# A three-layer decoder block: the values' product in three fp32r passes instead of one fp32 product

### Which function is being tuned?

```python
x = layernorm(x + attention(x))        # D = 256, 16 heads of 128, 4 groups of keys and values
x = layernorm(x + retention(x, ctx))
x = layernorm(x + experts(x))

# the attention
Q = (x @ Wq + bq).reshape(b, s, KV, G, DH)
K = (x @ Wk + bk).reshape(b, s, KV, DH)
V = (x @ Wv + bv).reshape(b, s, KV, DH)
attn = softmax(einsum("bqkgd,bpkd->bkgqp", Q, K) / sqrt(DH))
out = einsum("bkgqp,bpkd->bqkgd", attn, V).reshape(b, s, H * DH) @ Wo + bo
```

### Which lines change?

Wv and yT get a rounded and a remaining part each, and the values' product becomes three fp32r passes. ScalarE writes yT's rounded part from PSUM, and VectorE writes its remainder from PSUM. The rounded part of the turned probabilities moves from VectorE to ScalarE, where it stands behind the copies of the unit before. ScalarE rounds Wv ahead of unit 0, and GpSimd makes Wv's remainders in units 0 and 1. The output weights' parts are made one unit later, and the load of ctxT, whose place yT's remainder takes, waits for the first four quarters of the values. From batch 8 on VectorE's remainder waits for the last scores.

```diff
-            Wo, ctxT = place(before, "Wo", H * D), place(before, "ctxT", B * D)
+            Wo = place(before, "Wo", H * D)
+            with ExitStack() as once:
+                yT0_lo = place(once, "yT0_lo", DK * H * P, F32R)
+            ctxT = place(before, "ctxT", B * D)
             with ExitStack() as once:
...
-        yT = [sb("yT0", DK * H * P), Wq]
+        with ExitStack() as once:
+            yT0_hi = place(once, "yT0_hi", DK * H * P, F32R)
+        yT0 = sb("yT0", DK * H * P)
...
+        yT_hi = [[t[:, k * H * P:(k + 1) * H * P] for k in range(DK)] for t in (yT0_hi, Wq_lo)]
+        yT_lo = [[yT0_lo[:, k * H * P:(k + 1) * H * P] for k in range(DK)], [xT_r[:, 0:H * P], q_second[0]]]
+        Wv_hi, Wv_lo = [xoT_r, x2_r], [x2T_r, WkT_hi[:, 0:KV * DH]]
         bq, bv, bo = sb("bq", H), sb("bv", KV), sb("bo", D)
...
-        def mix_dst(b):
-
-            dst = yT[b // BT][:, :].rearrange("p (k h t) -> p k h t", k=DK, h=H)
-            return (dst[:, :, :, b % BT * OWN:(b % BT + 1) * OWN],
-                    mix_bank[b % PAIR][:, :].rearrange("p (k h s) -> p k h s", k=DK, h=H))
+        def of_batch(t, b):
+
+            return t.rearrange("p (h t) -> p h t", t=P)[:, :, b % BT * OWN:(b % BT + 1) * OWN]
+
+        def mixed(b, k):
+
+            return mix_bank[b % PAIR][:, k.start * D:k.stop * D].rearrange("p (h s) -> p h s", s=OWN)
 
...
-            sp.dma_start(ctxT[:, :], a["ctxT"]).then_inc(ctxT_in, 16)
...
+            sp.wait_ge(o_ready, KV)
+            sp.dma_start(ctxT[:, :], a["ctxT"]).then_inc(ctxT_in, 16)
             sp.wait_ge(y_ready, B)
             sp.dma_start(ctx_all[:, :], a["ctx"]).then_inc(ctx_in, 16)
...
                 pool.tensor_tensor(p3, p3, each, ALU.mult).then_inc(prob_ready, 1)
                 if u + 2 < UNITS:
                     inputs_lo(u + 2)
-                if u >= 2:
-                    out_weights_hi(u - 2)
-            for n in range(UNITS - 2, 2 * KV):
+                if u < DK:
+                    pool.wait_ge(wv_hi_ready, u + 1)
+                    pool.tensor_tensor(Wv_lo[u][:, :], Wv[:, u * KV * DH:(u + 1) * KV * DH], Wv_hi[u][:, :], ALU.subtract
+                                       ).then_inc(wv_lo_ready, 1)
+                if u >= 3:
+                    out_weights_hi(u - 3)
...
                 for bi in range(PAIR):
                     b = PAIR * u + bi
                     if u:
-                        pe.wait_ge(y_out, b - PAIR + 1)
+                        pe.wait_ge(y_lo_out, b - PAIR + 1)
                     for k in range(DK):
                         mm = product(mix_bank[bi][:, k * D:(k + 1) * D], parts(x_hi, x_lo, b * D + k * P, P),
                                      parts(PT_hi[u % 2], PT_lo[u % 2], bi * D, D), True, True)
...
             def values(n):
                 i, j = n // KV, n % KV
                 if n == 0:
-                    pe.wait_ge(wv_in, 16)
+                    pe.wait_ge(wv_lo_ready, DK)
                 if j == 0:
-                    pe.wait_ge(y_out, (i + 1) * BT)
+                    pe.wait_ge(y_lo_out, (i + 1) * BT)
                 if n >= 2:
                     pe.wait_ge(o_out, n - 1)
                 for k in range(DK):
-                    at = (k * H + j * G) * P
-                    mm = pe.matmul(o_bank[n % 2][:, :], Wv[:, k * KV * DH + j * DH:k * KV * DH + (j + 1) * DH],
-                                   yT[i][:, at:at + G * P], start=k == 0, stop=k == DK - 1)
+                    heads = slice(j * G * P, (j + 1) * G * P)
+                    mm = product(o_bank[n % 2][:, :], parts(Wv_hi[k], Wv_lo[k], j * DH, DH),
+                                 (yT_hi[i][k][:, heads], yT_lo[i][k][:, heads]), k == 0, k == DK - 1)
                 mm.then_inc(o_ready, 1)
 
             def out_project(n):
...
             def take_mixed(u):
                 for b in range(PAIR * u, PAIR * (u + 1)):
                     act.wait_ge(y_ready, b + 1)
-                    dst, src = mix_dst(b)
                     for k in range(DK):
-                        ins = act.activation(dst[:, k], src[:, k], ACT.Copy)
-                    ins.then_inc(y_out, 1)
+                        ins = act.activation(of_batch(yT_hi[b // BT][k], b), mixed(b, slice(k, k + 1)), ACT.Copy)
+                    ins.then_inc(y_hi_out, 1)
+
+            def value_weights_hi(k):
+                act.wait_ge(wv_in, 16)
+                act.activation(Wv_hi[k][:, :], Wv[:, k * KV * DH:(k + 1) * KV * DH], ACT.Copy).then_inc(wv_hi_ready, 1)
 
             def values_hi(n):
                 act.wait_ge(o_ready, n + 1)
...
             inputs_hi(2)
             act.wait_ge(gram_ready, 1)
             act.activation(gram[:, :], gram_bank[:, 0:XH * HD], ACT.Copy).then_inc(gram_out, 1)
+            for k in range(DK):
+                value_weights_hi(k)
             for u in range(UNITS):
                 if u:
                     take_mixed(u - 1)
+                act.wait_ge(pt_ready, u + 1)
+                act.activation(PT_hi[u % 2][:, :], turn_bank[:, :], ACT.Copy).then_inc(pt_hi_ready, 1)
                 if u + 2 < UNITS:
                     exps(u + 2)
                 if u == 1:
...
                     dve.wait_ge(prob_ready, u - 1)
                 dve.reciprocal(share[u % 2][:, :], mass[u % 2][:, :]).then_inc(share_ready, 1)
 
+            def take_mixed(u):
+
+                if u == UNITS // 2:
+                    dve.wait_ge(score_ready, UNITS)
+                for b in range(PAIR * u, PAIR * (u + 1)):
+                    dve.wait_ge(y_hi_out, b + 1)
+                    if b < BT:
+                        dve.tensor_tensor(of_batch(yT0_lo[:, :], b), mixed(b, slice(0, DK)), of_batch(yT0_hi[:, :], b),
+                                          ALU.subtract).then_inc(y_lo_out, 1)
+                    else:
+                        for k in range(DK):
+                            ins = dve.tensor_tensor(of_batch(yT_lo[1][k], b), mixed(b, slice(k, k + 1)), of_batch(yT_hi[1][k], b),
+                                                    ALU.subtract)
+                        ins.then_inc(y_lo_out, 1)
+
             def take_turned(u):
-                dve.wait_ge(pt_ready, u + 1)
-                if u >= 2:
-                    dve.wait_ge(y_ready, PAIR * (u - 1))
-                dve.tensor_copy(PT_hi[u % 2][:, :], turn_bank[:, :]).then_inc(pt_hi_ready, 1)
+                if u:
+                    take_mixed(u - 1)
                 if 0 < u < UNITS - 1:
                     shares_of(u + 1)
                 dve.wait_ge(pt_hi_ready, u + 1)
...
                 take_turned(u)
                 if u + 2 < UNITS:
                     maxima(u + 2)
-                if u >= 2:
+                if u >= 3:
+                    out_weights_lo(u - 3)
+                if u == UNITS - 1:
                     out_weights_lo(u - 2)
                 part = u - UNITS // 2
                 if part >= 0:
                     take_values(part)
+            take_mixed(UNITS - 1)
             for n in range(UNITS - 2, 2 * KV):
                 out_weights_lo(n)
             take_values(KV)
```

More of the change, by code:

```diff
@@ L125, in program @@
         with ExitStack() as once:
-            Wo_hi = []
+            Wo_hi, q_second = [], []
             for k in range(DK):
                 Wo_hi.append(place(once, f"Wo_hi{k}", H * D // 2, F32R))
-                place(once, f"q_second{k}", H * D // 2)
+                q_second.append(place(once, f"q_second{k}", H * D // 2, F32R)[:, :])
         qp = sb("qp", DK * H * TOK)
@@ L144, in program @@
         cross_w, route_w = sb("cross_w", XCOLS), sb("route_w", RCOLS)
+        with ExitStack() as once:
+            xoT_r = place(once, "xoT_r", DK * TOK, F32R)
         xoT, xo = sb("xoT", DK * TOK), sb("xo", TILES * D)
-        x1, x2, x2T = sb("x1", TILES * D), sb("x2", TILES * D), sb("x2T", DK * TOK)
+        x1 = sb("x1", TILES * D)
+        with ExitStack() as once:
+            x2_r, x2T_r = place(once, "x2_r", TILES * D, F32R), place(once, "x2T_r", DK * TOK, F32R)
+        x2, x2T = sb("x2", TILES * D), sb("x2T", DK * TOK)
+        yT_hi = [[t[:, k * H * P:(k + 1) * H * P] for k in range(DK)] for t in (yT0_hi, Wq_lo)]
+        yT_lo = [[yT0_lo[:, k * H * P:(k + 1) * H * P] for k in range(DK)], [xT_r[:, 0:H * P], q_second[0]]]
+        Wv_hi, Wv_lo = [xoT_r, x2_r], [x2T_r, WkT_hi[:, 0:KV * DH]]
         bq, bv, bo = sb("bq", H), sb("bv", KV), sb("bo", D)
@@ L190, in program @@
         slot = [xT[:, 0:WCOLS], x_all[:, 0:WCOLS], qp[:, 0:WCOLS], qp[:, WCOLS:2 * WCOLS]]
-        spread = [yT[0][:, f * TOK:(f + 1) * TOK] for f in range(F)]
+        spread = [yT0[:, f * TOK:(f + 1) * TOK] for f in range(F)]
         at = F * TOK
-        xe = [yT[0][:, at + n * DK * TOK:at + (n + 1) * DK * TOK] for n in range(2)]
+        xe = [yT0[:, at + n * DK * TOK:at + (n + 1) * DK * TOK] for n in range(2)]
         at += 2 * DK * TOK
-        low, silu = yT[0][:, at:at + TOK], yT[0][:, at + TOK:at + 3 * TOK]
```

(10 more changed lines are left out.)

### What does the profiler show before the change?

One profiled execution on the slowest core, in us unless ns is written; L12 is line 12 of the kernel. 1 busy time (PEld: TensorE's weight loads), 2 busy tenths in 40 slices (PEclk: granted clock), 3 DMA queues, 4 the chain that ended last, 5 costly groups with the idle time before them and its releaser, 6 DMA issues. The chain is left out here.

```text
span 202.2 us, 3397 instructions; the slowest of 8 cores (187.7 to 202.2 us)
## 1 busy us (share of the span) xinstructions
PE 189.5 (94%) x1212; PEld 162.9 (81%) x1212; DVE 119.4 (59%) x276; ACT 94.4 (47%) x253; POOL 90.8 (45%) x83
## 2 busy tenths in 40 slices
PE   7899999699999999999989999979899999999990
PEld 6789989699997777776867678768698898989870
DVE  0186564336666554342142855364689999899865
ACT  3175563826856522343226113160577565585341
POOL 0043040535784248100009999900187877876000
PEclk9998888768888888888888888876888888999997
DMA  5999999788100000290389930002265674400001
GB/s 126 250 287 366 289 302 395 202 284 296 50 0 3 0 0 0 100 308 29 89 225 310 365 128 2 0 27 93 77 185 170 219 236 134 182 0 0 0 5 52
DMA packets 9297, 29.25 MB, mean 145 GB/s; under 512 B 2112, under 2 KB 3904, under 8 KB 7744
## 3 DMA queue, kind: packets, MB, share of 16 engines
q1 hardware_dynamic: 9280, 29.03, 45.7%
HBM read 28.69 MB, written 0.33 MB: 144 GB/s over the span
## 5 line engine op out<-in xcount | busy, mean ns | idle before, releaser
L484 POOL TENSOR_TENSOR w_lo<-qp,w_hi 128x512 fp32r<-128x512 f32 (+1 forms) x12 | 15.1, 1275 | 18.5 <-ACT w_hi L1080 18.5
L491 PE MATMUL bank<-xe_hi,w_hi 128*128 128x256 f32 x64 | 19.9, 310 | 0.1
L555 PE MATMUL bank<-xT,qp 128*128 128x128 f32 x128 | 19.7, 322 | 0.0
L555 PEld LDWEIGHTS bank<-xT,qp 128*128 128x128 f32 x128 | 19.0, 236 | 0.1
L434 POOL TENSOR_TENSOR probs<-probs,share 128x512 f32<-128x512 f32 x8 | 8.3, 1040 | 24.0 <-DVE share L1180 24.0
L953 ACT ACTIVATE probs<-bank,bias 128x128 f32<-128x128 f32 x32 | 11.3, 365 | 16.6 <-DVE bias L1174 16.6
L492 PE MATMUL bank<-xe_lo,w_hi 128*128 128x256 f32 x64 | 19.0, 296 | 0.0
L493 PE MATMUL bank<-xe_hi,w_lo 128*128 128x256 f32 x64 | 18.9, 296 | 0.0
L419 POOL TENSOR_TENSOR x_lo<-x_all,x_hi 128x512 fp32r<-128x512 f32 x8 | 10.2, 1276 | 11.0 <-ACT x_hi L922 11.0
L491 PEld LDWEIGHTS bank<-xe_hi,w_hi 128*128 128x128 f32 x64 | 13.3, 208 | 1.5 <-issue 1.5
L1195 DVE SCALAR_TENSOR_TENSOR OT_lo<-bank,bv,OT_hi 128x512 fp32r<-128x512 f32 x8 | 6.0, 751 | 14.1 <-ACT OT_hi L970 14.1
(11 more groups left out here) (228 smaller groups left out, 591.7 us busy)
## 6 DMA issues: line engine op xcount, KB each, us to landing
qp<-in_expert_w SPq DMA_DIRECT2D x4, 1024.0 KB, 9.9
Wq<-in_expert_scale SPq DMA_DIRECT2D x8, 320.0 KB, 7.8
Wq<-in_Wq SPq DMA_DIRECT2D x8, 256.0 KB, 7.0
xT<-in_xT SPq DMA_DIRECT2D x4, 512.0 KB, 13.5
x_all<-in_x SPq DMA_DIRECT2D x4, 512.0 KB, 14.6
Wo<-in_Wo SPq DMA_DIRECT2D x1, 2048.0 KB, 14.9
ctxT<-in_ctxT SPq DMA_DIRECT2D x1, 2048.0 KB, 23.5
ctx_all<-in_ctx SPq DMA_DIRECT2D x1, 2048.0 KB, 11.0
```

The source lines that it names most:

```text
L484: pool.tensor_tensor(w_lo[f % SPLITS][:, first:last], w[:, first:last], w_hi[f % SPLITS][:, first:last], ALU.subtract).then_inc(w_lo_pool, 1)
L491: pe.matmul(out, w_parts[0], x_parts[0], start=start, stop=False)
L555: mm = pe.matmul(score_bank[u % 2][:, col:col + S], qp[:, at:at + P], xT[:, b * D + k * P:b * D + (k + 1) * P], start=k == 0, stop=k == DK ...
```

### What were the times without the change?

| what | value |
|---|---|
| time, median of 2 runs | 205.11 us (203.77 to 206.45) |
| profiled execution, its time | 204.05 us |
| profiled execution, span of its slowest core (core 6) | 202.2 us |
| spans of the 8 cores | 187.7 to 202.2 us |
| mean granted TensorE clock, core 6 (core 2) | 0.835 (0.987) |
| busy on core 6: TensorE, VectorE, ScalarE, GpSimd | 189.5, 119.4, 94.4, 90.8 us |
| 44 to 60 us: TensorE, VectorE, ScalarE busy of 16.0 us | 16.0, 9.84, 11.34 us |
| 60 to 82 us: TensorE, VectorE, ScalarE busy of 22.0 us | 22.0, 11.77, 9.86 us |
| 82 to 104 us: TensorE, VectorE, ScalarE busy of 22.0 us | 21.77, 8.23, 6.31 us |
| granted TensorE clock of core 6, 44 to 104 us | 0.81 |

### What happened to the run time?

The edit cost 2.1% of the run time.

The changed kernel takes 208.82 us (median of 11 runs, 207.7 to 211.21), the kernel before 204.46 us (median of 10 runs, 203.41 to 207.15). The ratio is 1.0211 with a 95% interval of 1.016 to 1.0263: slower, by about 4.4 us; whether by more than 2% stays open. The prediction was 206.0 us in a range of 201.5 to 210.5 us.

A forecast was written before the change was run, and what follows sets the result against it. The prediction took TensorE to bound the attention on the slowest core. It set 4.4 us saved against about 5.3 us lost, net 0.9 us longer: 206.0 us, range 201.5 to 210.5 us.

The forecast's parts named there:

- The saving: TensorE's values product: six fp32r passes cost 1.58 us against 2.13, saving 0.55 us a quarter, 4.4 us over 8 quarters.
- The loop: VectorE and ScalarE: late PT_lo delays the next maximum, exponentials and copies; delay carried on; about 5.3 us lost in all.
- Its closing step: Unit 2: PT_hi on ScalarE stands behind the yT copies; PT_lo and mix wait, starting about 53.4 us instead of 51.65.
- 1, 1.8 and 1 us: Losses claimed for units 1, 2 and 3; unit 2 the worst, since ScalarE also rounds x there.
- Units 4 to 6: Unit 5 loses 1 us, as its remainders wait for the last scores and hold PT_lo; no loss listed for 4 and 6.
- the forecast's way to a clearly slower kernel: Loop over ScalarE and VectorE also paces units 4 and 5, eating the saving: about 210 us; slower by over 2%: 0.20.
- Wv's roundings: Roundings of Wv ahead of unit 0, claimed to cost 0.5 us.
- From unit 6 on: No exponentials are left from unit 6 on, so the values' saving is kept there.
- ctxT landed in time: ctxT, loaded later, should still land before its use near 101 us.

### Why was the prediction right in direction and short in size?

The main cause of the slowdown: with yT's remainders on VectorE, the chain of PT_lo, next maximum, bias, exponentials, copies of yT, remainders and next PT_lo became a closed loop of 5.87 us (6.83 us where ScalarE also rounds x), and units 1 to 4 went at its pace instead of TensorE's 4.3 to 4.5 us (6.0 with a quarter of the values). Up to mix 4 this cost 6.4 us at the granted clock of 0.81, net of a first saving. That it is the loop and not TensorE is shown by the same kernel at full clock: 5.91, 6.84 and 5.89 us for stretches that took 5.91, 6.83 and 5.87 us at 0.81.

Of each turn, 1.0 us is VectorE's bias waiting for GpSimd's remainder of x: with GpSimd made to wait for the bias instead, the loop took 4.87 us, and at full clock the way from the first mix to mix 4 took 21.2 us instead of 25.4 (18.0 in the kernel before). Whole runs with all cores near full clock then took 194.67 to 195.31 us, about 4 us above the one such run of the kernel before on the same chip; the changed kernel took 200.18 to 203.77 us on another chip, 6 to 10 us above the one there. That the remainders stand ahead of PT_lo matters little by itself: with PT_hi and PT_lo moved ahead of them as well, that way took 20.9 us.

- **The saving** was forecast as 0.55 us a quarter, 4.4 us in all, by TensorE's price of six fp32r passes against one fp32 product. Right: a quarter and its output projection took 3.17 us instead of 3.71, and the last four quarters gave back 2.2 us.
- **The loop** was forecast: PT_lo late, so the next maximum, exponentials and copies late, and the delay carried on. Right in kind. Its closing step was named as PT_hi standing behind the copies on ScalarE. That step was not the last one: with PT_hi alone put back on VectorE the kernel took 209.9 us and the mix still waited 2.31 us, since the remainders, which the forecast let hold PT_lo in unit 5 alone, ended later than PT_hi (64.13 against 63.85 us in unit 3).
- **Its size** is the step that failed: 1, 1.8 and 1 us were put down for units 1 to 3, and they measured 1.5, 2.3 and 1.6 us. The forecast put no price on the bias, 128x4 numbers between the maximum and the exponentials, which had taken 0.17 to 0.29 us on the slowest core; behind the late PT_lo it fell on GpSimd's remainder of x each time and took up to 1.18 us. The 1.0 us a turn that this costs, over units 1 to 4, is most of the gap. The trace of the kernel before shows it too, on core 2 at full clock: 0.66 to 1.17 us in units 1 to 4. That the forecast came as near as it did is in part luck: without the bias's wait the three stretches took 4.83, 5.81 and 4.87 us at full clock, 0.4, 1.3 and 0.6 us over the kernel before at 0.81, so by this estimate the 1, 1.8 and 1 us were too much for what they were meant to price.
- **Units 4 to 6**: 1 us was forecast for unit 5, for remainders that wait for the last scores, and nothing for units 4 and 6. With 0.55 us of saving added back to the stretches that end in mixes 4, 5 and 6 (+0.97, +0.26, +0.08 us), the loss was 1.5, 0.8 and 0.6 us. Unit 5 was about right, and for the reason given: its remainders started with the last scores at 76.30 us, after 0.90 us of waiting for them. Unit 4 goes at the loop's pace, as the forecast's way to a clearly slower kernel had it.
- **Wv's roundings** ahead of unit 0, forecast as 0.5 us: from the first scores to the first mix it took 10.66 us, against 9.37 to 10.64 us on the cores of before at 0.81, so 0 to 1.3 us; at full clock 10.11 against 8.46 us. It is PT_hi's place behind them on ScalarE that makes them cost this: with PT_hi on VectorE and the roundings kept, it took 8.46 us again at full clock.
- **From unit 6 on** the saving was to be kept. In unit 6 it was lost (+0.08 us), from unit 7 on it was kept: -0.38 and -2.20 us. ctxT landed in time, as said: 10.3 us after its issue at 90.09 us, for a use at 108.64 us.

Without Wv's roundings, which lie ahead of these stretches, 4.8 us of loss was forecast and 8.5 us occurred (1.5, 2.3, 1.6, 1.5, 0.8, 0.6 and 0.2 in unit 7), against a saving of 4.4 us as forecast. So the sum gave 0.9 us with the roundings, and the time went up by 4.4 us.

Left open: with GpSimd made to wait and PT_hi and PT_lo put ahead of the remainders, a loss remains (from the first mix to the first cross scores 55.23 us against 51.64 of the kernel before, at full clock). Its waits name the remainders, as the mix needs the bank that they read; that they cause it is not shown, since a kernel without them was not tried. How much the wait of the bias is worth in a whole run at 0.81 rests on one run, 204.64 us, against 207.7 to 211.21 us of the changed kernel.

### What carries over to other kernels?

Engines that are busy for little more than half of a stretch (VectorE 7.54 and ScalarE 7.13 of 12.8 us here) can still set its pace together: before work is moved to idle engines, add up the chain from one turn of the pipeline to the next (here PT_lo to PT_lo) and compare it with the busiest engine's period, with every instruction that the new order puts into it. Delayed work also meets new neighbours: a short instruction that moves under another engine's long one can cost its whole length, and a wait on the other side, where there was time for it, took that away here. And a new order changes both the chain and the neighbours, so a run with another order is no test of the chain until the durations in it are compared as well.

### What was not expected of the hardware?

In the changed kernel a VectorE tensor_scalar on 128x4 numbers in SBUF took 0.17 us alone and 1.01 to 1.18 us when a GpSimd tensor_tensor of 1.28 us had begun just before, and ended 0.02 to 0.03 us after it; the maximum and PT_lo, which read PSUM, kept their 0.66 to 0.69 us beside GpSimd. The other way round, with GpSimd made to wait for the bias, its remainder of x took 1.65 us instead of 1.29 when VectorE made Wo's remainder (0.69 us, both inputs in SBUF) at the same time. The profile counts such a wait as busy time of the instruction, so it shows only as a duration that is too long for the shape.
